# One version of q for position strips and scores, the bias difference as three rows of the position operand

## The diff under test

The parts of q exist once, with the u bias. The strip matmul takes 75 rows: rows 72 to 74 of the q buffers hold ones, and rows 72 to 74 of the position operand hold, for each head and position, the three bf16 parts of (v - u)·rp. These are computed at the start: VectorE sums the identity by heads and scales it with the bias difference, two small products on TensorE give 16 rows of 1024 values, ScalarE and VectorE split them, and GpSimd writes them into the operand with three transfers, for which the first strip matmul waits. The q buffers number five instead of two plus two (four in a tile, the fifth in the room of integer weights), and GpSimd fills their rows 64 to 95 with ones before anything is loaded. The list of stored parts has two kinds instead of three; its semaphore counts follow.

```diff
-        qv_parts = nc.dram_tensor("qv_parts", (NB, H, SPLITS, DH, L), BF16, kind="Internal").ap()
-        qu_parts = nc.dram_tensor("qu_parts", (NB, H, SPLITS, DH, L), BF16, kind="Internal").ap()
+        q_parts = nc.dram_tensor("q_parts", (NB, H, SPLITS, DH, L), BF16, kind="Internal").ap()
...
-        qu_st = sb("qu_st", [P, 2, GROUP, L], BF16)
-        qv_st = sb("qv_st", [P, 2, GROUP, L + 2], BF16)
+        q_st = sb("q_st", [P, Q_RING - 1, GROUP, L + 2], BF16)
...
+        late_q = w_int[:, :, :].rearrange("p a n -> p (a n)").bitcast(BF16)[:, 0:GROUP * (L + 2)]
+        q_rooms = [q_st[:, i] for i in range(Q_RING - 1)] + [late_q.rearrange("p (h n) -> p h n", h=GROUP)]
...
+        c_rooms = [arena[:, at:at + L].bitcast(BF16) for at in (1536, 3840, 4352)]
+        c_rest = area(6144, 2 * L)
+        diff = work[:, 7168:7169]
+        by_head = work[:, 7184:7184 + H]
+        by_wave = work[:, 7200:7200 + H]
...
-            def load_qv(g):
+            def load_q(g):
 
                 b, h = divmod(GROUP * g, H)
                 if h == 0:
-                    after_parts(sp, 3 * b)
-                if g >= 2:
-                    sp.wait_ge(S["raw_done"], CHUNKS * GROUP * (g - 1))
+                    after_parts(sp, 2 * b)
+                if g == Q_RING - 1:
+                    sp.wait_ge(S["late_ones"], 2)
+                if g >= Q_RING:
+                    sp.wait_ge(S["scored"], TPB * GROUP * (g - Q_RING + 1))
                 for r in range(SPLITS):
                     rows = slice(r * SPLITS * DH, (r + 1) * SPLITS * DH)
-                    sp.dma_start(qv_st[rows, g % 2, :, 0:L],
-                                 qv_parts[b, h:h + GROUP].rearrange("h s d n -> (s d) h n")).then_inc(ld_qv[g % 2], 16)
-
-            def load_quk(g):
+                    sp.dma_start(q_rooms[g % Q_RING][rows, :, 0:L],
+                                 q_parts[b, h:h + GROUP].rearrange("h s d n -> (s d) h n")).then_inc(ld_q[g % Q_RING], 16)
+
+            def load_k(g):
 
                 b, h = divmod(GROUP * g, H)
                 if h == 0:
-                    after_parts(sp, 3 * b + 1)
-                    after_parts(sp, 3 * b + 2)
+                    after_parts(sp, 2 * b + 1)
                 if g >= 2:
                     sp.wait_ge(S["scored"], TPB * GROUP * (g - 1))
                 for r in range(SPLITS):
                     rows = slice(r * SPLITS * DH, (r + 1) * SPLITS * DH)
-                    sp.dma_start(qu_st[rows, g % 2],
-                                 qu_parts[b, h:h + GROUP].rearrange("h s d n -> (s d) h n")).then_inc(ld_quk[g % 2], 16)
                     sp.dma_start(k_st[rows, g % 2],
-                                 k_parts[b, h:h + GROUP, r:r + SPLITS].rearrange("h s d n -> (s d) h n")).then_inc(ld_quk[g % 2], 16)
+                                 k_parts[b, h:h + GROUP, r:r + SPLITS].rearrange("h s d n -> (s d) h n")).then_inc(ld_k[g % 2], 16)
...
             load_rp(0, 0, AHEAD)
-            load_qv(0)
+            sp.wait_ge(S["ones"], 2)
+            load_q(0)
+            load_q(1)
             store_part(1)
-            store_part(2)
-            load_qv(1)
             store_window(0)
-            load_quk(0)
+            load_k(0)
...
+                    load_k(n // GROUP + 1)
+                if n % GROUP == 0 and n + GROUP * Q_RING <= PAIRS:
+                    load_q(n // GROUP + Q_RING - 1)
...
-            pool.memset(qv_st[:, :, :, L:], 0.0).then_inc(S["init"], 1)
+            pool.wait_ge(S["init"], 2)
+            pool.memset(q_st[64:96], 1.0).then_inc(S["ones"], 1)
+            pool.wait_ge(S["ones"], 1)
+            pool.memset(q_st[:, :, :, L:], 0.0).then_inc(S["ones"], 1)
+            pool.wait_ge(S["ones"], 2)
+            pool.sem_inc(S["init"], 1)
...
             pool.memset(ones_rows, 1.0).then_inc(S["bias_rows"], 1)
+            pool.wait_ge(S["bias_rows"], 1)
+            pool.memset(q_rooms[Q_RING - 1][64:96], 1.0).then_inc(S["late_ones"], 1)
+            pool.wait_ge(S["late_ones"], 1)
+            pool.memset(q_rooms[Q_RING - 1][:, :, L:], 0.0).then_inc(S["late_ones"], 1)
...
             spread_values(0)
             x_low(0)
+            pool.wait_ge(S["c_low"], 1)
+            for s in range(SPLITS):
+                pool.dma_start(rp_st[ROWS + s:ROWS + s + 1, :, :], c_rooms[s][0:H, :]).then_inc(c_in, 16)
...
             part1(0, B(2))
-            part1(1, B(2))
+            act.wait_ge(S["c_done"], 2)
+            act.activation(c_rooms[0][0:H], bank[2][0:H].rearrange("p a n -> p (a n)"), ACT.Copy).then_inc(S["c_high"], 1)
             part2(0)
-            part1(2, B(3))
+            part1(1, B(3))
+            act.wait_ge(S["c_rest"], 1)
+            act.activation(c_rooms[1][0:H], c_rest[0:H], ACT.Copy).then_inc(S["c_mid"], 1)
             part2(1)
...
+            dve.tensor_reduce(by_head, ident.rearrange("p (h d) -> p h d", d=DH), AX.X, ALU.add).then_inc(S["qk"], 1)
+            c[0] += 1
+            link(dve.tensor_tensor(diff, vb_col[:, :], ub_col[:, :], ALU.subtract))
+            dve.tensor_scalar(by_head, by_head, diff, None, ALU.mult).then_inc(S["by_head"], 1)
...
+            dve.wait_ge(S["by_wave_done"], 1)
+            dve.tensor_copy(by_wave, B(4)[:, 0:H]).then_inc(S["by_wave"], 1)
...
             rest(0, B(2))
-            rest(1, B(2))
+            dve.wait_ge(S["c_high"], 1)
+            dve.tensor_tensor(c_rest[0:H], bank[2][0:H].rearrange("p a n -> p (a n)"), c_rooms[0][0:H], ALU.subtract)\
+                .then_inc(S["c_rest"], 1)
             part3(0)
-            rest(2, B(3))
+            rest(1, B(3))
+            dve.wait_ge(S["c_mid"], 1)
+            dve.tensor_tensor(c_rooms[2][0:H], c_rest[0:H], c_rooms[1][0:H], ALU.subtract).then_inc(S["c_low"], 1)
             part3(1)
...
+            pe.wait_ge(S["by_head"], 1)
+            pe.matmul(B(4)[:, 0:H], wr_nat, by_head, start=True, stop=True).then_inc(S["by_wave_done"], 1)
...
+            pe.wait_ge(S["by_wave"], 1)
+            pe.wait_ge(S["rp_high"], 1)
+            pe.wait_ge(S["rp_rest"], 1)
+            for k in range(2):
+                pe.matmul(B(4 + k)[0:H, :], by_wave, place[:, k * L:(k + 1) * L], start=True, stop=True).then_inc(S["c_done"], 1)
...
-                slot = n // GROUP % 2
+                slot = n // GROUP % Q_RING
+                if c == 0 and n == 0:
+                    pe.wait_ge(c_in, 16 * SPLITS)
                 if c == 0 and n % GROUP == 0:
-                    pe.wait_ge(ld_qv[slot], 16 * SPLITS * (n // (2 * GROUP) + 1))
+                    pe.wait_ge(ld_q[slot], 16 * SPLITS * (n // (Q_RING * GROUP) + 1))
                 if c == 0:
                     if n in (0, AHEAD, 2 * AHEAD):
                         pe.wait_ge(ld_rp[n // AHEAD], 48)
                 if g >= 2:
                     after_raw_out(pe, g - 2)
                 for at, width, q, e in PIECES[c]:
-                    ins = pe.matmul(raw_bank(g)[:, at:at + width], qv_st[0:ROWS, slot, n % GROUP, q:q + P], rp_st[0:ROWS, h, e:e + width],
-                                    start=True, stop=True)
+                    ins = pe.matmul(raw_bank(g)[:, at:at + width], q_rooms[slot][0:ROWS + SPLITS, n % GROUP, q:q + P],
+                                    rp_st[0:ROWS + SPLITS, h, e:e + width], start=True, stop=True)
...
-                    pe.wait_ge(ld_quk[slot], 32 * SPLITS * (n // (2 * GROUP) + 1))
+                    pe.wait_ge(ld_k[slot], 16 * SPLITS * (n // (2 * GROUP) + 1))
                 if U >= 2:
                     pe.wait_ge(S["summed"], U - 1)
-                pe.matmul(B(U % 2), qu_st[0:ROWS, slot, n % GROUP, i * P:(i + 1) * P],
+                pe.matmul(B(U % 2), q_rooms[n // GROUP % Q_RING][0:ROWS, n % GROUP, i * P:(i + 1) * P],
```

More of the change, by code:

```diff
@@ L29 @@
 ROWS = SPLITS * SPLITS * DH
+Q_RING = 5
 PAIRS = NB * H
@@ L179, in s_ @@
             return S[name]
-        names = ["cast", "dve_self", "sd", "xn_ready", "turned_a", "evac_a", "proj", "part1", "rest", "part2",
+        names = ["cast", "dve_self", "sd", "xn_ready", "turned_a", "evac_a", "proj", "part1", "rest", "part2", "by_head", "by_wave_done", "by_wave", "c_done", "c_high", "c_rest", "c_mid", "c_low",
                  "part3", "aggr", "init", "v_zero", "rp_done", "rp_high", "rp_rest", "rp_mid", "rp_split", "offset_0",
@@ L187, in build @@
                  "wcd", "wcb", "moed", "moes", "lmax", "lexp", "pmax", "pexp", "attn", "attnT", "attnTs", "pj",
-                 "spilled", "l1_in", "logits", "late_sum", "dots_own", "dots_old", "dots_sum", "moe_gated", "xn3_a", "xn3_v",
+                 "spilled", "l1_in", "logits", "late_sum", "ones", "late_ones", "dots_own", "dots_old", "dots_sum", "moe_gated", "xn3_a", "xn3_v",
                  "gth", "fin", "stored", "pool_order", "bias_rows", "product_used", "product", "probs",
@@ L192, in build @@
             s_(n)
-        parts_out = [sem(f"parts_out{m}") for m in range(3 * NB)]
+        parts_out = [sem(f"parts_out{m}") for m in range(2 * NB)]
```

(136 more changed lines are left out.)

## The computation

```python
q = heads(xn @ Wq.T); k = heads(xn @ Wk.T); v = heads(xn @ Wv.T)
rp = heads(sin_positions @ Wr.T)                 # 2*L-1 relative positions
AC = einsum('bhid,bhjd->bhij', q + u_bias, k)    # scores by content
BD = rel_shift(einsum('bhid,hjd->bhij', q + v_bias, rp))   # scores by position
out = softmax((AC + BD) / sqrt(8)) @ v
```

## Where the time went without the edit

| what | value |
|---|---|
| time, median of 3 runs | 602.29 us (602.14 to 603.12) |
| the profiled execution | 607.48 us, span 605.7 us |
| busy share of the span | PE 81%, DVE 65%, ACT 57%, POOL 42% |
| bytes moved by DMA | 185.18 MB in 88844 packets, mean 306 GB/s |
| chain that ended last | DMA 33%, PE 32%, DVE 14%, SPq 8%; of it windows<-work 25% |
| 0 to 50 us | PE busy 22.50 us, DMA share 0.73 |
| 50 to 540 us | DMA share 0.97 to 1.02 in each stretch read |
| 540 to 606 us | DVE busy 56.55 us, DMA share 0.06 |

### Profiler output for the unedited kernel

How to read it: one execution, slowest core, us unless ns; L and a number is a source line. 1 busy time by engine, 2 the same in 40 slices (tenths; PEclk the granted TensorE clock), 3 DMA queues, 4 the chain that set the end, 5 groups by cost and what they waited for, 6 DMA issues and landing times.

```text
span 605.7 us, 10859 instructions
## 1 busy us (share of the span) xinstructions
PE 489.8 (81%) x3333; PEld 312.6 (52%) x3333; DVE 391.2 (65%) x970; ACT 346.1 (57%) x675; POOL 255.8 (42%) x370
## 2 busy tenths in 40 slices
PE   3452868989869799989999799998987999895855
PEld 1211535667545456655555476554654765453553
DVE  2641645665556675658667756875676558668996
ACT  3531735766666575656676667665767666453620
POOL 2801433533436544425555534354564433656000
PEclk9855886999998989989998999998999999986995
DMA  7679989999999899999999999999999999940002
GB/s 207 169 264 335 354 264 362 361 357 349 356 351 368 306 330 336 363 367 366 378 365 372 372 361 359 354 377 350 351 353 356 375 350 377 348 194 1 2 0 69
DMA packets 88844, 185.18 MB, mean 306 GB/s; under 512 B 9276, under 2 KB 38460, under 8 KB 88444
## 3 DMA queue, kind: packets, MB, share of 16 engines
q1 hardware_dynamic: 87172, 183.02, 86.0%
q10 hardware_dynamic: 1520, 1.22, 0.7%
q0 software_dynamic: 96, 0.26, 0.2%
HBM read 90.09 MB, written 94.37 MB: 305 GB/s over the span
## 4 chain that ended last, share of the span: by engine, by line
DMA 33%; PE 32%; DVE 14%; SPq 8%; issue 5%; ACT 5%; POOL 2%; ACTq 0%; DVEq 0%
DMA windows<-work 25%; PE bank L1462 8%; PE bank L1398 6%; PE bank L1474 5%; PE bank L1452 4%; SPq L397 3%; DMA qv_parts<-qkv_st 2%; PE bank L1518 2%; DMA qv_st<-qv_parts 2%; PE bank L1544 2%; DVE work L1031 2%; DMA k_st<-k_parts 2%; ACT work L771 1%; DVE arena L349 1%; DVE work L1051 1%
## 5 line engine op out<-in xcount | busy, mean ns | idle before, releaser
L603 POOL TENSOR_SCALAR work<-work,s_max 128x512 f32<-128x512 f32 x256 | 184.5, 722 | 264.9 <-DVE s_max L1051 263.8
L785 ACT ACTIVATE arena<-bank 128x512 f32<-128x512 f32 x256 | 153.2, 607 | 68.4 <-PE bank L1462 67.8
L771 ACT ACTIVATE work<-bank 128x512 f32<-128x512 f32 x192 | 115.0, 601 | 115.7 <-PE bank L1398 63.0
L1398 PE MATMUL bank<-rp_st,qv_st 72*128 72x128 bf16 (+2 forms) x768 | 124.6, 270 | 49.2 <-DVE work L1031 18.1
L1462 PE MATMUL bank<-small,work 128*128 128x128 f32 x1024 | 160.1, 280 | 3.5 <-ACT arena L785 2.0
L1051 DVE CUSTOM_DVE_ANT_0 work<-bank,arena 128x512 f32<-128x512 f32 x172 | 117.4, 685 | 70.1 <-PE bank L1452 69.4
L1462 PEld LDWEIGHTS bank<-small,work 128*128 128x128 f32 x1024 | 130.7, 145 | 52.0 <-issue 27.5
L1031 DVE COPY work<-bank 128x512 f32<-128x512 f32 x128 | 88.2, 689 | 65.2 <-PE bank L1398 34.7
L1398 PEld LDWEIGHTS bank<-rp_st,qv_st 72*128 72x128 bf16 x768 | 62.0, 104 | 119.8 <-issue 57.1
L1452 PE MATMUL bank<-k_st,qu_st 72*128 72x512 bf16 x256 | 100.8, 394 | 4.3 <-DMA k_st<-k_parts 2.2
L1051 DVE CUSTOM_DVE_ANT_0 work<-bank,w_nat 128x512 f32<-128x512 f32 x84 | 57.5, 685 | 31.7 <-PE bank L1452 31.5
(11 more groups left out here) (194 smaller groups left out, 464.2 us busy)
## 6 DMA issues: line engine op xcount, KB each, us to landing
windows<-work SPq DMA_DIRECT2D x128, 640.0 KB, 8.9
arena<-windows SPq DMA_DIRECT2D x86, 512.0 KB, 8.1
w_nat<-windows SPq DMA_DIRECT2D x42, 512.0 KB, 8.0
qv_st<-qv_parts SPq DMA_DIRECT2D x96, 48.0 KB
qu_st<-qu_parts SPq DMA_DIRECT2D x96, 48.0 KB
k_st<-k_parts SPq DMA_DIRECT2D x96, 48.0 KB
l_rows<-qkv_st SPq DMA_DIRECT2D x3, 768.0 KB, 10.6
work<-l_rows SPq DMA_DIRECT2D x1, 2304.0 KB, 9.9
```

Of the source, the lines that this page charges most:

```text
L603: pool.tensor_scalar(s_sb[:, U % 4, :], s_sb[:, U % 4, :], -1.0, s_max[:, U % 8:U % 8 + 1], ALU.mult, ALU.add).then_inc(S["shifted"], 1)
L771: act.activation(raw_spot(g), raw_bank(g), ACT.Copy).then_inc(S["raw_act"], 1)
L785: act.activation(probT[:, n % 2, :, i * P:(i + 1) * P], B(2 + U % 2).rearrange("p (c q) -> p c q", c=TPB), ACT.Exp, scale=SCALE).then_inc( ...
L1398: ins = pe.matmul(raw_bank(g)[:, at:at + width], qv_st[0:ROWS, slot, n % GROUP, q:q + P], rp_st[0:ROWS, h, e:e + width], start=True, stop= ...
```

## Forecast, written ahead of the run

The prediction took the DMA engines to bound the kernel from about 55 to 540 us. It summed 602.3 - 16 (bytes) - 1 (fewer issues, earlier q loads) + 6 (longer start) to about 591 us, range 582 to 600.

## Timing with the edit

New time over old: 0.9607, so faster.

The change makes the kernel faster: 578.48 us (median of 4 runs, 577.46 to 580.68) against 602.25 us, a ratio of 0.9607 with a 95% interval of 0.9577 to 0.9637. That is 23.8 us, where 11 were forecast. All ratios here leave out runs in a slower state, so that a ratio need not be the quotient of the two medians beside it. The profiled execution of after has a span of 578.9 us, against 605.7 us.

What follows compares the result with a forecast made beforehand.

Steps and rivals of the forecast that it cites:

- Direction and stage: Whole kernel: faster, at a chance of 0.87, through bytes removed from the DMA-bound stage from about 55 to 540 us.
- the tail: After 540 us: claimed to be unchanged.
- The failed step: DMA-bound stage, about 55 to 540 us: 5.6 to 5.7 MB removed at 359 GB/s save about 16 us.
- The term of 1 us: DMA-bound stage: a little more from fewer issues on SyncE and q loaded far ahead, 1 us in the sum.
- A term that the prediction put at nothing: Steady stretch: TensorE busy 109 of 120 us; the sum has no term for a change in its own time.
- The start: First strip matmul waits for three GpSimd transfers: from 29.6 to near 38 to 39 us, about 9 us late.
- a net 6 us: Start: of the 9 us delay, two or three come back before the steady stage, leaving net plus 6 us.
- The slack of TensorE: Steady stretch: 11 us in 120, about 9%, against bytes saved of some 3%, so most of the saving should arrive.
- 75 rows instead of 72: Strip matmul: the added rows should cost nothing that is seen.
- The five buffers for q: Loading q far ahead: with fewer SyncE issues, a little more gain, together 1 us in the sum.

## Looking back

### Why the prediction was right in direction and wrong in size

The main cause of the measured outcome: 96 reads and 12 stores of the second version of q left SyncE's transfer stream in the stage that its transfers pace, and their number, forecast at no more than 1 us, was worth about 14 us (8 to 20) apart from their bytes. With the same 6.3 MB put back as dead weight, the kernel lost 24.7 us in pieces of 1 KB and 23.9 us in pieces of 3 KB, all that the change had won. With the bytes put back in 36 transfers instead of 108 it lost 13.1 us. With 108 transfers of next to no bytes it lost 14.0 us. An estimate that takes bytes and number as two terms of a sum: at equal bytes, 72 transfers cost 10.8 us (about 6 to 15), 0.15 us each; 108 of them then cost 16 us, and some 8 us are left for the bytes, each uncertain by some 7 us. The run with tiny transfers says 14 us for the number, which agrees.

- Direction and stage: right. The prediction saw the gain in the stage that the transfers pace, and it lies between the first and the last addition of scores, 482.6 us before and 448.1 us after in the traces, and the tail of 63.5 us did not move.
- The failed step: the prediction read a DMA share of 1.00 as "bytes are the bound", priced the removed 5.7 MB at 359 GB/s as 16 us, and gave the fewer issues on SyncE, together with the earlier loading of q, 1 us ("a little more"). The term of 1 us was mis-sized: the number of transfers was worth about 14 us (8 to 20). That the bytes, with some 8 to 10 us left for them, were priced too high is likely and not shown, since 16 us lie at the edge of the uncertainty. The profile before had a hint: nine reads for two pairs took 5.9 us of SyncE's stream between two transfers of windows (4.7 to 5.0 us in later groups). SPq stood at 8% of the chain that ended last; that was no sure sign, for with 90 of the reads left out the kernel before was 22.4 us faster and SPq still stood at 6%.
- A term that the prediction put at nothing: TensorE's own time. It took TensorE's 109 of 120 us as fixed. Between the first and the last addition of scores the same 3036 instructions kept it busy for 426.5 us before and for 412.6 us after, at a mean granted clock of 0.95 and 0.98, which is 13.9 of the 34.5 us that this stage became shorter. With the transfers put back in pieces of 1 KB they took 425.6 us at 0.95 again. So the clock rose and fell with the transfers, and its part is inside the prices above and not beside them: a transfer that makes TensorE wait costs the wait, and slower matmuls with it. No run held the clock fixed, so the two parts of a price are not separated.
- Why the number counts: each issue occupies SyncE for about 0.4 us (416 ns in the median for the reads of qv, 440 ns for the tiny ones added), and window stores and fetches stand behind them in the same fixed order. SyncE was not issuing all the time: it waited 94.0 us in all for windows to land before, and still 66.6 us with the tiny transfers added. With these, the DMA engines' own packet time grew by 3.4 us and the span by 15.9 us, so the DMA engines stood idle for longer. That SyncE's stream is the place, rather than some fixed work of the DMA queue per transfer, is read from the waits and the chain of that run; no run issued the same transfers from another engine.
- The start: right in the main. The first strip matmul, which waits for the three new transfers, was forecast for 38 to 39 us (its terms add up to 39.3) and ran at 37.93 us, 8.3 us later than before. Of this, 2 to 3 us were forecast to come back before the steady stage; only 0.6 us did, and the first addition of scores came 7.7 us later, where a net 6 us were forecast.
- The slack of TensorE, forecast to be enough: right in that it did not stop the gain from arriving. It was busy 112.72 of 120 us in a steady stretch after, against 109.07 us before, for 837 instructions instead of 774; 75 rows instead of 72 cost nothing that the strip matmul's durations show (216, 270 and 528 ns at the least, the median and the most, both before and after).
- The five buffers for q, which load it further ahead: not forecast to matter much, and the fifth doesn't. With four the kernel took 577.8 us.
- What stays open: the steady stage gained about 31 us by the medians (23.7 plus the 7.7 us of the start), and the transfers put back took 24 to 25 us. Some 7 us are not assigned, uncertain by 3 to 4 us (the ratios are 0.9607 and 1.0017, each known to 0.003 to 0.004). The transfers put back held up no matmul, and the splitting of the second version on ScalarE and VectorE was not put back; no run separates these. In the profiled executions the steady stage with all transfers put back in pieces of 1 KB is 470.1 us, where the kernel before has 482.6 us: TensorE is idle for 44.5 us instead of 56.1, and busy for as long. In the kernel before with the 90 later reads of qu left out, which no matmul then waited for, the gain was 22.4 us (18.8 to 26.0).

The Trainium skill, "Perfetto Trace Analysis", section "Identifying Performance Opportunities", calls the occupancy of the DMA engines misleading as a sign of the bound. The runs here agree: the share stood at 1.00 at 359 GB/s, and 108 transfers fewer brought 378 GB/s at 1.02. The same page of the Trainium skill, section "What "DMA-bound" means", names the sequencer that issues the transfers as one of the things a kernel bound by DMA can be bound on, with a track solid with issues as the sign. That sign was not met, for SyncE waited 94.0 us for windows before, and yet the number of issues cost time. The section also says that large descriptors are what matters in that case. The runs here do not show that: pieces of 3 KB for 1 KB changed nothing (23.9 against 24.7 us), and fewer transfers did.

The Trainium skill, "DMA: Bandwidth & Descriptors", section "Rules for kernel authors", says to merge many small transfers into one large one. The runs agree, for added transfers whose data nobody uses: one read of 144 KB in place of three of 48 KB, and one store of 384 KB in place of three, were worth 10.8 us over 72 transfers saved.

### What to carry to other kernels

Where one engine issues all transfers in a fixed order, price a removed or added transfer twice: by its bytes, and by its place in that stream (here 0.13 to 0.15 us of the end time for each, moved bytes apart, known to about a half of that, and what TensorE's clock gave back or took included). A DMA share near 1.00 does not tell that only bytes count; look also at how many issues stand between two large transfers, and at whether a shorter wait would let TensorE run at a higher granted clock. Merging the three replicated reads of a group into one is as worth trying as saving their bytes; for the reads of q and k that are used, no run tried it.

### What the runs showed that was not expected

- Piece size did not matter at this size: 96 x 48 + 12 x 128 = 6144 added pieces of 1 KB, and 96 x 16 + 4 x 128 = 2048 of 3 KB, cost 24.7 and 23.9 us.
- A share of 1.00 is not a measure of capacity: from 210 to 330 us before and after show 1.00 and 1.02, at 359 and 378 GB/s. Before, a share of 1.02 stood at 365 GB/s from 330 to 450 us.
- 108 transfers of 1 KB each, 0.1 MB together, cost 14.0 us in a kernel that moves 179 MB.
- The same 3036 TensorE instructions of the steady stage took 13.9 us less after the change, at a mean granted clock of 0.98 instead of 0.95.
